# Moving eight transposes one turn later on TensorE in a fused state-space, expert and attention kernel

**Profiler page.** One profiled execution on the slowest core, in us unless ns is written; L12 is line 12 of the kernel. 1 busy time (PEld: TensorE's weight loads), 2 busy tenths in 40 slices (PEclk: granted clock), 3 DMA queues, 4 the chain that ended last, 5 costly groups with the idle time before them and its releaser, 6 DMA issues.

```text
span 398.8 us, 7207 instructions
## 1 busy us (share of the span) xinstructions
PE 366.5 (92%) x2290; PEld 216.5 (54%) x2290; DVE 281.9 (71%) x505; ACT 246.7 (62%) x451; POOL 202.4 (51%) x337
## 2 busy tenths in 40 slices
PE   5687999989999998999999999999999999889997
PEld 2144455545545345656586546555555565464587
DVE  4999998999987453333367777778877887254555
ACT  3779999999835311222326258888888888734111
POOL 0026899998760357888431648555554552300000
PEclk9966999999999999999999989999999999999999
DMA  7246787896300133221160000000000000000012
GB/s 207 84 114 199 240 252 252 262 292 179 109 0 0 53 102 105 65 73 39 54 207 18 0 2 2 2 2 0 0 0 0 0 2 2 2 0 2 0 39 68
DMA packets 21691, 30.19 MB, mean 76 GB/s; under 512 B 4218, under 2 KB 12066, under 8 KB 21666
## 3 DMA queue, kind: packets, MB, share of 16 engines
q1 hardware_dynamic: 20226, 25.94, 20.8%
q0 software_dynamic: 1440, 3.93, 3.5%
HBM read 25.67 MB, written 4.19 MB: 75 GB/s over the span
## 4 chain that ended last, share of the span: by engine, by line
PE 65%; ACT 16%; DVE 7%; POOL 5%; issue 5%; DMA 1%; SPq 0%; POOLq 0%; ACTq 0%; DVEq 0%
PE ps L800 8%; PE ps L670 7%; PE ps L765 6%; ACT gate_z L1005 5%; PE ps L753 5%; PE ps L786 4%; ACT decay L988 4%; PE ps L625 4%; PE ps L776 3%; PE ps L890 3%; PE ps L914 3%; POOL rot L1625 3%; PE ps L688 3%; PE ps L604 3%; POOL read L1625 2%
## 5 line engine op out<-in xcount | busy, mean ns | idle before, releaser
L1495 DVE TENSOR_REDUCE row_max<-ps 128x4 f32<-128x1024 f32 x64 | 78.0, 1222 | 23.2 <-PE ps L765 23.1
L1299 DVE TENSOR_TENSOR_SCAN state<-decay,ps 128x1024 f32<-128x1024 f32 x21 | 47.2, 2269 | 1.7 <-PE ps L497 1.6
L765 PE MATMUL ps<-turnedT 24*128 24x256 f32 x256 | 39.8, 355 | 0.0
L786 PE MATMUL ps<-queryT,turnedT 26*128 26x256 f32 x256 | 32.4, 328 | 5.3 <-ACT drive L1142 2.1
L1142 ACT ACTIVATE state<-ps 128x1024 f32<-128x1024 f32 x32 | 32.8, 1025 | 4.8 <-PE ps L786 3.6
L1142 ACT ACTIVATE drive<-ps 128x1024 f32<-128x1024 f32 x32 | 32.8, 1025 | 4.6 <-PE ps L786 3.6
L511 PE MATMUL ps<-read,consts 128*128 128x512 f32 x64 | 32.3, 629 | 2.5 <-POOL read L1625 2.2
L1005 ACT ACTIVATE gate_z<-rot,b_cols 128x256 f32<-128x256 f32 x80 | 33.8, 494 | 0.0
L765 PEld LDWEIGHTS ps<-turnedT 24*128 24x128 f32 x256 | 21.0, 184 | 20.1 <-issue 10.4
L1719 POOL COPY gu_w<-c_rows 128x64 f32 (+1 forms) x32 | 7.6, 236 | 48.0 <-PE ps L800 48.0
L511 PE MATMUL ps<-rot,consts 128*128 128x512 f32 x64 | 29.9, 594 | 0.3 <-POOL rot L1625 0.3
(11 more groups left out here) (232 smaller groups left out, 847.6 us busy)
## 6 DMA issues: line engine op xcount, KB each, us to landing
c_rows<-bc_saved_rows SPq DMA_DIRECT2D x32, 256.0 KB, 4.3
gu_w<-in_gu_w SPq DMA_DIRECT2D x9, 512.0 KB, 5.0
drive<-bc_saved_rows SPq DMA_DIRECT2D x12, 256.0 KB, 4.5
down_w<-in_down_w SPq DMA_DIRECT2D x9, 256.0 KB, 6.0
x_tok<-in_x SPq DMA_DIRECT2D x1, 1024.0 KB, 5.9
scaled_rows<-decay SPq DMA_DIRECT2D x4, 256.0 KB, 2.2
read<-routed_rows SPq DMA_DIRECT2D x4, 256.0 KB, 3.6
out<-x_tok SPq DMA_DIRECT2D x8, 128.0 KB, 1.7
```

The source lines that it names most:

```text
L765: ins = mm(ps[:, ROW_BANKS[g], j * L:(j + 1) * L], rowsT[rows_of(g, SPLIT), k, j * P:(j + 1) * P], keysT[rows_of(g, SPLIT), k, :], start=T ...
L786: ins = mm(ps[:, 4 + g % 2, j * L:(j + 1) * L], keysT[rows_of(g, SPLIT + 2), k, j * P:(j + 1) * P], queryT[k % 2][rows_of(g, SPLIT + 2), : ...
L1299: vec.tensor_tensor_scan(into, decay_of[i % DECAYS], drive_ps[i % 2], 0.0, ALU.mult, ALU.add) \
L1495: vec.tensor_reduce(row_max[:, k % 2, :, 2 * pair:2 * pair + 2].rearrange("p j g -> p g j"), ps[:, ROW_BANKS[2 * pair]:ROW_BANKS[2 * pair] ...
```

**Old kernel.**

| what | value |
|---|---|
| median of three runs | 400.87 us |
| the profiled execution's own time, and its span | 400.87 us, 398.8 us |
| TensorE (PE) busy | 366.5 us, 92% |
| VectorE (DVE) busy | 281.9 us, 71% |
| ScalarE (ACT) busy | 246.7 us, 62% |
| GpSimd (POOL) busy | 202.4 us, 51% |
| idle time of VectorE before its scans (line 1299), by group | 1.7 us, 0.6 us |
| mean of one scan / of one decay / of one GpSimd product | 2269 / 707 / 2370 ns |

**Reference program.**

```python
u = silu(conv(in_proj_w @ ctx) + conv_b)
x_dbl = x_proj_w @ u                     # dt_lo, Bm (16 rows), Cm (16 rows)
delta = softplus(dt_proj_w @ dt_lo + dt_proj_b)
def step(state, xs):
    d_t, B_t, C_t, u_t = xs
    dA = exp(d_t[..., None] * A)
    state = state * dA + (d_t * u_t)[..., None] * B_t[:, None, :]
    y_t = einsum('ben,bn->be', state, C_t)
    return state, y_t
y = (scan(step) + D * u) * silu(layernorm(x))
x = x + y
# then: routed experts, cross attention over 32 heads, low-rank experts
```

**Patch.** In TensorE's program the call `turn_du(1)` moves. Before, it stood in turn i = 10, behind `turn_drive(12)` and ahead of `add_y(9)`. Now it stands in turn i = 11, ahead of `turn_drive(13)` and behind `add_y(9)`. No other engine's program changes.

```diff
             for i in range(UNITS):
+                if i == ROW_UNITS[FIRST_ROWS - 1]:
+                    turn_du(1)
                 if i + 2 in TURNED_UNITS:
                     turn_drive(i + 2)
-                if i == ROW_UNITS[FIRST_ROWS - 1] - 1:
-                    turn_du(1)
                 if i == DS + 8:
                     add_skip(1)
```

**Predicted.** The prediction took VectorE's scans, fed by TensorE transposes and ScalarE decays, to set the pace around 60 us. It added scan 16's 2.76 us delay to 400.87 us and forecast 403.6 us, range 401.6 to 405.4.

**Outcome.** The edit cost 0.58% of the run time.

| | before | after |
|---|---|---|
| median | 400.45 us (13 runs, 398.77 to 402.98) | 402.5 us (13 runs, 401.7 to 404.78) |
| ratio after to before | | 1.0058, 95% interval 1.0033 to 1.0083 |
| span of the profiled execution | 398.8 us | 401.3 us |
| scan 12 starts (line 1299) | 60.59 us | 61.66 us |
| scan 16 starts | 71.06 us | 74.97 us |

The kernel became slower by 0.58% by the ratio, or 2.3 us of 400.45 (interval 1.3 to 3.3 us); the two medians of the table stand 2.05 us apart. The two profiled executions already stood 1.07 us apart at scan 12, before the change acts, so stretches are compared here, not times from the start: from scan 12 to scan 16 it took 10.47 us before and 13.31 us after, 2.84 us more. From scan 16 to scan 31 it took 41.09 us before and 41.08 us after. The whole loss arises within four scans and then stays.

The account below looks back on a forecast made before the run.

Parts of the forecast that it names:

- VectorE's scans set the pace around 60 us: Around 60 us VectorE's scans were taken as the limit, each fed by a TensorE transpose and a ScalarE decay.
- The transposes cost TensorE nothing in their old place: At 58.43 us, line 486: TensorE still idled 0.89 us behind them until GpSimd's product released line 511 at 60.39.
- ScalarE's copy waits for the moved transposes and starts 3.25 us later: Line 995: the copy, started at 60.03 us before, would wait until the moved transposes end at 63.28.
- The decays up to that of unit 16 have no room, so scan 16 starts 2.76 us later: ScalarE's queue behind the copy: decays without idle time end at 73.82 instead of 70.57 us; scan 16 had started at 71.06.
- TensorE's own delay of 0.9 us is contained in it: Moved transposes alone would push scan 13 back some 0.9 us; this lies within the 2.76 us, not added.
- The whole shift is carried to the end: From scan 16 on, little idle remains and later stages are serial, so all 2.76 us reach the end.
- The strongest way to no loss: VectorE's later short waits for TensorE vanish, shrinking the shift to about one transpose group or less; time near 401.0 us.
- The total, 403.6 us: Whole kernel: 400.87 us plus the 2.76 us shift; range 401.6 to 405.4 us.

**Why the prediction was right, and where its total was off.**

The kernel became slower, by 0.58% (402.5 us against 400.45 us), because ScalarE, which works in order, waited 3.14 us to copy transposes whose values it did not need until three of the scan's 32 units later. That wait delayed the decays which feed VectorE's scans, and the stretch from scan 12 to scan 16 grew from 10.47 to 13.31 us.

**VectorE's scans set the pace around 60 us.** This step missed, though no term of the sum hangs on it. In the kernel before, VectorE waited some 0.3 us for TensorE ahead of each of scans 14, 15 and 16, and TensorE ran there without idle time: its transposes and products for one unit take 2.59 us, which is the distance of those scans.

```profile
64.81 1.04 PE L497 MATMUL ps<-consts,gate_z 128*128 128x128 f32 x8
65.68 1.88 PE L511 MATMUL ps<-rot,consts 128*128 128x512 f32 x4
67.40 1.04 PE L497 MATMUL ps<-consts,gate_z 128*128 128x128 f32 x8
```

So TensorE set the pace, and ScalarE was slower still: it needs 2.82 us for one such unit, and kept up only because it was ahead. Its decays of units 14 (63.61 + 1.31), 15 (66.43 + 1.32) and 16 (69.25 + 1.32) were ready 0.96, 0.72 and 0.49 us ahead of their scans.

```profile
66.43 1.32 ACT L988 ACTIVATE decay<-delta,neg_a 128x510 f32<-128x510 f32 x2
```

That is why both delays came through: TensorE's 0.87 us at once, and ScalarE's but for this lead.

**The transposes cost TensorE nothing in their old place.** Right. TensorE waited 0.89 us for GpSimd's product right behind them. After the move that wait is 1.79 us. With two of the eight transposes in the old place, and six left out, the kernel took 399.5 us against 399.65, the same within the interval.

**ScalarE's copy waits for the moved transposes and starts 3.25 us later.** Right. The copy started at 60.03 us before and at 64.32 after. Less the 1.07 us by which the profiled execution after was already behind, that is 63.25 us, where 63.28 was forecast. With the transposes left in the new place and the copy moved one unit back in ScalarE's program, so that it works through most of the wait, its gap fell to 0.55 us and the stretch to 11.31 us. With TensorE's order left as it was and ScalarE's copy alone made to wait, the stretch was 13.38 us, the full loss.

The Trainium skill says, in "PSUM — Partial Sum Buffer", section "Engine vs sequencer instructions", that the queues of ScalarE, VectorE and GpSimd are strict FIFO. The traces agree: the scaling of unit 14 did not overtake the copy and began at 66.32 us, behind both copies, though with the copy moved one unit back it ran at 60.05 us.

**The decays up to that of unit 16 have no room, so scan 16 starts 2.76 us later.** Right; 2.84 us was measured. Counted from scan 12, those decays ended 3.24 us later. Before, they were ready 0.49 us ahead of scan 16, which waited for TensorE, and this part costs nothing; after, the scan began 0.09 us behind them (74.88 and 74.97), which the prediction had put at nothing. 3.24 - 0.49 + 0.09 = 2.84.

**TensorE's own delay of 0.9 us is contained in it.** Right. With the copy moved back, so that most of ScalarE's wait is gone, 0.83 us stayed; with ScalarE's wait alone the stretch was 13.38 us, not shorter than the 13.31 us with both. The two are not added.

**The whole shift is carried to the end.** Right up to the last scan, which started 2.83 us later counted from scan 12. The strongest way to no loss had been that the later short waits of VectorE vanish and absorb the shift. They did not: VectorE's timeline of the kernel after still has both.

```profile
104.39 2.29 DVE L1299 TENSOR_TENSOR_SCAN state<-decay,ps 128x1024 f32<-128x1024 f32 x1 [0.29 <-PE ps L497]
106.98 2.29 DVE L1299 TENSOR_TENSOR_SCAN state<-decay,ps 128x1024 f32<-128x1024 f32 x1 [0.30 <-PE ps L497]
```

Such a wait ends with TensorE, and TensorE's own work had been held up by the scans: in the kernel after its transposes (line 497) of 88.65 us waited 0.32 us for a scan, as those of 84.74 us had waited 0.66 us before, and from there it ran without idle time past both scans. Its transposes so came 3.91 us later by the time axis, and scan 31 came 3.90 us later. The stages behind gave nothing back either: from the last scan to the first row maximum (line 1495) it took 113.06 us before and 113.07 after, and from the last row maximum to the end of the span 59.9 us in both.

**The total, 403.6 us, was 1.1 us above the measured 402.5.** Its sum was 400.87 + 2.76 = 403.63, and two terms were off. The start, 400.87 us, was the median of three runs; thirteen gave 400.45. And the 2.76 us added measured 2.05 us between the medians and 2.3 us by the ratio, with an interval (1.3 to 3.3) that holds the forecast, while the traces put the loss in the scans at 2.83 us. The runs do not resolve the difference of half a microsecond. In the two profiled executions the difference in span is only 2.5 us, and there the rows show what else differed: TensorE's granted clock. In the kernel before, the windows view has these rows (columns as above):

```profile
20.00:30.00 10.00, 8.14 (x20) 4.09 (x20) 9.25 (x11) 7.89 (x13) 2.47 (x2) 0.66 0.44 113
230.00:240.00 10.00, 9.10 (x73) 4.83 (x74) 6.84 (x12) 5.40 (x9) 5.35 (x16) 0.83 0.01 2
```

and in the kernel after:

```profile
20.00:30.00 10.00, 8.85 (x20) 4.42 (x20) 8.47 (x13) 7.08 (x11) 2.46 (x2) 0.50 0.37 116
230.00:240.00 10.00, 9.17 (x59) 4.64 (x57) 7.99 (x12) 3.95 (x8) 5.12 (x16) 1.00 0.00 0
```

The clock's low spells fell in other places. An earlier one put the kernel after 1.07 us behind ahead of scan 12: its four projections of line 461 near 20 us took 3.78 us where they took 2.96 before, and the next matmuls started at 24.46 against 23.39 us. One between 230 and 240 us cost the kernel before some 1.4 us: from the first to the last row maximum of line 1495 it took 113.7 us (225.2 to 338.9), against 112.3 us in the kernel after (229.1 to 341.4) and also in the kernel before with six transposes left out, both with a clock of 1.00 in that stretch. 2.83 + 1.07 - 1.4 gives the 2.5 us of the spans.

**What to carry to other kernels.**

A filler on one engine must be judged by who is waiting for its result in program order, not by who needs it next as data: here moving 0.87 us of TensorE's work cost 2.84 us, because ScalarE's queue stood still at its copy and everything behind it with it. Look at the reader's busy time in that stretch: ScalarE, 62% busy over the span, was busy for 17.97 of 18 us there and could make nothing up. The Trainium skill says in "Perfetto Trace Analysis", section "Optimization Strategy", that a kernel can have several regimes in which the most-contended engine changes; the trace of the kernel before agrees: TensorE is the busiest engine of the span (92%, ScalarE 62%), but in these 18 us ScalarE is (17.97 us, TensorE 17.11). If a producer must come later, the consumer's instruction has to move back as well: the copy one unit later regained 2.00 of the 2.84 us in the scans.

**What the runs showed of the hardware.**

TensorE's granted clock has low spells. They fell at different times in the traces of the two kernels, the mean granted clock differs between runs of the same kernel, and the time that goes with it is as large as the effect studied. A share of 0.50 of full speed in a stretch of 10 us, in the kernel after, is the lower of the two levels, 1.2 GHz; the kernel before had 0.66 in the same stretch. Runs of the kernel before with a mean granted clock of 0.987 had a median of 399.17 us (13 runs), those with 0.983 had 400.30 us (4 runs) and those with 0.979 had 401.77 us (5 runs). For the kernel after these were 402.12 us (15 runs), 402.81 us (5 runs) and 404.08 us (7 runs), not taken side by side with the others. At equal clock the kernels so stand 2.95, 2.51 and 2.31 us apart. What starts a low spell was not tried.
